# Eight results on one engine: the last products of a graph network in a new order

### Which function is being tuned?

```python
h = jnp.maximum(_layernorm(x, axis=-1), 0.0)
x = x + _L0_gnn_ref(h, adj, W1, b1, W2, b2, W3, b3)
h = jnp.maximum(_layernorm(x, axis=-1), 0.0)
# _L1_gnn_ref:
q, k = jnp.split(h @ Wqk, 2, axis=-1)
v = h @ Wv
agg = jnp.einsum('bij,bjd->bid', adj, k * mask[:, :, None])
w = inv_scale * mask * jnp.einsum('bid,bid->bi', q, agg)
x = x + jax.nn.softmax(w, axis=1)[:, :, None] * v
```

### What does the change do?

VectorE makes the results of all eight graphs with the operation that it had used for six. `scale_v` of ScalarE and `add_v` of GpSimd are gone, with their semaphores. The products v now come in the order of graphs 3, 2, 1, 0, 4, 5, 7, 6 (before 4, 3, 1, 0, 2, 5, 7, 6), graphs 3, 2 and 4 in the banks 4, 7 and 6, and VectorE makes the results in that order. The stores go out as pair 1, pair 0, and graphs 4, 5, 7, 6 (before graph 4, pair 1, graph 5, pair 0, graphs 7, 6).

```diff
--- before.py
+++ after.py
@@ -24,7 +24,6 @@
 CORES = 8
 EPS = 1e-5
 BANKS = 8
-EARLY_PAIRS = 1
 BY_CHUNK = {"o1": (0, 1, 2, 3), "o2": (0, 1, 2, 3)}
 WHOLE_IN_PSUM = {"o1": (2, 3), "o2": (3,)}
 T_BY_GRAPH = (2,)
@@ -39,20 +38,20 @@
 
 
 STORE_ORDER = """
-graph:4 pair:1 graph:5 pair:0 graph:7 graph:6
+pair:1 pair:0 graph:4 graph:5 graph:7 graph:6
 """
 SP_ORDER = """
 x:0 x:1 first:0 adj:1 weight:w1 weight:w2 x:3 adj:3 weight:w3 x:2 adj:2 qk:0 qk:1 b3:0 weight:wv
 """
 PE_ORDER = """
 warm:12 zT:0/5 zT:1/7 o1:0/2 o1:1/4 s2:0/3 s2:1/1 zT:3/0 o2:0/2 o2:1/7 o1:3/1 zT:2/4 s3:0/0 s2:3/6 x1:0/2 o1:2/5 o2:3/1 s3:1/2 s2:2/4 x1:1/5 s3:3/2 o2:2/1 m:0/5 h2T:0/6 x1:3/4 m:1 h2T:1/1 s3:2/3 agg:0/2 agg:1/0 x1:2/7 h2T:3/6 t:0/5 t:1/4 t:3/2 h2T:2/0 agg:3/3 agg:2/4 tg:4/7
-tg:5/5 v:4/6 turn_w:0/2 v:3/7 v:1/5 v_open:0 turn_p:0/0 v:0/1 v:2/4 v:5/3 v:7/5 v:6/1
+tg:5/5 v:3/4 turn_w:0/2 v:2/7 v:1/5 v_open:0 turn_p:0/0 v:0/1 v:4/6 v:5/3 v:7/5 v:6/1
 """
 ACT_ORDER = """
 center:0 zT_hi:0 w_hi:w2 zT_hi:1 o1:0 w_hi:w3 o1:1 h:3 s2:0 aT_hi:2 s2:1 zT_hi:3 h:2 o2:0 o2_hi:1 qk_hi:0 o1:3 o1_hi:3
 o2:1 s3_hi:0 aT_hi:3 zT_hi:2 qk_hi:1 s2:3 o1_hi:2 o1:2 o2_hi:3 s3_hi:1 o2:3 h2:0 s2:2 h2m_hi:0 s3_hi:3 o2:2 h2:1
 h2m_hi:1 h2T_hi:0 h2T_hi:1 s3_hi:2 m_hi:0 h2:3 agg:0 agg:1 h2m_hi:3 h2T_hi:3 h2:2 h2m_hi:2 h2T_hi:2 agg:3 agg:2 exp:0
-p_col:0 scale_v:0
+p_col:0
 """
 DVE_ORDER = """
 stats1:0 aggr1:0 stats1:1 minus_mean:0 aggr1:1 scale_aT:0 aT_hi:0 center:1 scale_aT:1 w_hi:w1 w_lo:w1 zT_lo:0 stats1:3
@@ -60,11 +59,11 @@
 w_hi:wv w_lo:wv o2_hi:0 o1_lo:3 s3_lo:0 zT_lo:2 x1:0 o2_lo:1 stats2:0 aggr2:0 o1_lo:2 shift2:0 s3_lo:1 o2_lo:3 x1:1
 stats2:1 aggr2:1 h2m_lo:0 s3_lo:3 shift2:1 o2_hi:2 x1:3 stats2:3 aggr2:3 h2m_lo:1 h2T_lo:0 shift2:3 s3_lo:2 m_lo:0
 x1:2 stats2:2 aggr2:2 h2T_lo:1 weigh:0 shift2:2 h2T_lo:3 weigh:3 weigh:2 weigh:1 h2m_lo:2 h2T_lo:2 weigh:7 weigh:6
-weigh:4 weigh:5 least:0 p_row:0 out:4 out:3 out:2 out:5 out:7 out:6
+weigh:4 weigh:5 least:0 p_row:0 out:3 out:2 out:1 out:0 out:4 out:5 out:7 out:6
 """
 POOL_ORDER = """
 pow1:0 pow1:1 w_lo:w2 pow1:3 pow1:2 aT_lo:2 o2_lo:0 add_b3:0 aT_lo:1 qk_lo:1 add_b3:1 pow2:0 minus_mask:0 add_b3:3
-aT_lo:3 qk_lo:0 pow2:1 o2_lo:2 pow2:3 add_b3:2 h2m:3 pow2:2 h2m_lo:3 add_v:0
+aT_lo:3 qk_lo:0 pow2:1 o2_lo:2 pow2:3 add_b3:2 h2m:3 pow2:2 h2m_lo:3
 """
 
 
@@ -235,8 +234,7 @@
         w_col_made, w_turned, w_least_made = sem("w_col_made"), sem("w_turned"), sem("w_least_made")
         e_made, e_inv_made, p_row_made = sem("e_made"), sem("e_inv_made"), sem("p_row_made")
         p_turned, p_col_made = sem("p_turned"), sem("p_col_made")
-        v_scaled, early_out_made = sem("v_scaled"), sem("early_out_made")
-        out_made = sems("out_made", range(GB * EARLY_PAIRS, B))
+        out_made = sems("out_made", range(B))
         out_stored = sem("out_stored")
 
         block = ctx.enter_context(nc.Block())
@@ -267,11 +265,8 @@
 
 
             def store_pair(p):
-                if p < EARLY_PAIRS:
-                    sp.wait_ge(early_out_made, on_pool["add_v", p])
-                else:
-                    for g in range(GB):
-                        sp.wait_ge(out_made[GB * p + g], 1)
+                for g in range(GB):
+                    sp.wait_ge(out_made[GB * p + g], 1)
                 sp.dma_start(out[p], x_pair[p][:]).then_inc(out_stored, 16)
 
             def store_graph(n):
@@ -344,14 +339,8 @@
                 pool.wait_ge(h2m_made, on_pool["h2m", p])
                 pool.tensor_tensor(node_lo[p][:], s2[p][:], node_hi[p][:].bitcast(F32), ALU.subtract).then_inc(h2m_lo_made[p], 1)
 
-            def add_v(p):
-
-                pool.wait_ge(v_scaled, p + 1)
-                pool.tensor_tensor(x_pair[p][:], x_pair[p][:], agg[p][:], ALU.add).then_inc(early_out_made, 1)
-
             step = {"minus_mask": negate_mask, "w_lo": weight_low, "qk_lo": qk_low, "pow1": lambda p: power(1, p), "pow2": lambda p:
-                    power(2, p), "add_b3": add_b3, "aT_lo": aT_low, "o2_lo": o2_low, "h2m": h2m_whole, "h2m_lo": h2m_low, "add_v":
-                    add_v}
+                    power(2, p), "add_b3": add_b3, "aT_lo": aT_low, "o2_lo": o2_low, "h2m": h2m_whole, "h2m_lo": h2m_low}
             for name, at in steps_of(POOL_ORDER):
                 step[name](at)
 
@@ -453,17 +442,7 @@
                 act.wait_ge(p_turned, q + 1)
                 nc.scalar.activation(p_col[q][:], ps_pcol(q), ACT.Copy).then_inc(p_col_made, 1)
 
-            def scale_v(p):
-
-                q, first = place[p]
-                act.wait_ge(p_col_made, q + 1)
-                for g in range(GB):
-                    act.wait_ge(v_done, on_pe["v", GB * p + g])
-                    last = nc.scalar.activation(agg[p][:, g], ps_v(GB * p + g), ACT.Copy, scale=p_col[q][:, first + g:first + g + 1])
-                last.then_inc(v_scaled, 1)
-
-            step = {"h": lambda p: normalize(1, p, h, h_made), "h2": lambda p: normalize(2, p, h, h2_made), "center": center,
-                    "scale_v": scale_v, "m_hi": m_high, "qk_hi": qk_high, "zT_hi": zT_high, "o1": o1_whole, "s2": s2_whole, "o2":
+            step = {"h": lambda p: normalize(1, p, h, h_made), "h2": lambda p: normalize(2, p, h, h2_made), "center": center, "m_hi": m_high, "qk_hi": qk_high, "zT_hi": zT_high, "o1": o1_whole, "s2": s2_whole, "o2":
                     o2_whole, "s3_hi": s3_high, "h2m_hi": h2m_high, "h2T_hi": h2T_high, "agg": agg_whole, "exp": exponential,
                     "p_col": p_column, "o1_hi": o1_high, "o2_hi": o2_high, "aT_hi": aT_high, "w_hi": weight_high}
             for name, at in steps_of(ACT_ORDER):
@@ -645,7 +624,7 @@
                     "x1": lambda p: (x1_made, on_dve["x1", p]), "h2T": lambda p: (h2T_lo_made, on_dve["h2T_lo", p]), "t": lambda p: (w_col_made, max(on_dve["weigh", GB * p + g] for g in range(GB))),
                     "tg": lambda n: (w_col_made, on_dve["weigh", n]),
                     "agg": lambda p: (agg_made, on_act["agg", p]), "turn_w": lambda q: (e_made, q + 1),
-                    "v": lambda n: (v_scaled, n // GB + 1) if n < GB * EARLY_PAIRS else (out_made[n], 1),
+                    "v": lambda n: (out_made[n], 1),
                     "turn_p": lambda q: (p_col_made, q + 1)}
             in_bank = {}
```

### What did one profiled run look like?

How to read it: one execution, slowest core, us unless ns; L and a number is a source line. 1 busy time by engine, 2 the same in 40 slices (tenths; PEclk the granted TensorE clock), 3 DMA queues, 4 the chain that set the end, 5 groups by cost and what they waited for, 6 DMA issues and landing times.

```text
span 56.9 us, 1173 instructions; the slowest of 8 cores (55.4 to 56.9 us)
## 1 busy us (share of the span) xinstructions
PE 52.1 (92%) x395; PEld 47.2 (83%) x395; DVE 41.1 (72%) x130; ACT 36.3 (64%) x78; POOL 24.7 (43%) x31
## 2 busy tenths in 40 slices
PE   1999789999999999999999999999999999999900
PEld 0343177899999999999999999999999998989800
DVE  2039294999999903699778997998999897336630
ACT  4400604769969999965999979969949780315000
POOL 4004500553046099369999656494585000002600
PEclk9999999999999999999999999999999999999999
DMA  0596979995200000000000000000000000002484
GB/s 0 153 298 116 283 240 321 341 261 214 85 6 12 0 0 0 0 0 0 6 0 0 0 12 0 0 0 0 0 0 0 0 0 0 12 0 91 177 329 141
DMA packets 3029, 4.40 MB, mean 77 GB/s; under 512 B 336, under 2 KB 1488, under 8 KB 3024
## 3 DMA queue, kind: packets, MB, share of 16 engines
q1 hardware_dynamic: 3024, 4.33, 25.1%
HBM read 3.28 MB, written 1.05 MB: 76 GB/s over the span
## 4 chain that ended last, share of the span: by engine, by line
PE 78%; DMA 12%; SPq 3%; DVE 2%; issue 1%; DVEq 0%
PE psum L670 65%; DMA w_raw<-in_w 12%; PE psum L759 6%; PE psum L710 3%; PE psum L794 3%; SPq L247 1%; DVE x_pair L628 1%; DVE w_hi L482 1%; SPq L253 1%; SPq L250 1%; PE psum L850 0%; PE psum L856 0%; DVEq L627 0%
## 5 line engine op out<-in xcount | busy, mean ns | idle before, releaser
L314 POOL TENSOR_TENSOR rstd<-mv,minus_half 128x2 f32<-128x2 f32 x8 | 6.2, 776 | 9.7 <-DVE mv L507 9.7
L498 DVE BATCH_NORM_STATS2 stats<-x_pair 128x6 f32<-128x256 f32 x16 | 6.0, 416 | 2.6 <-DMA x_pair<-in_x 2.5
L364 ACT ACTIVATE h<-x_pair,shift,rstd 128x256 f32<-128x256 f32 x12 | 6.6, 598 | 0.9 <-DVE shift L514 0.7
L682 PE MATMUL psum<-zeros 128*128 128x512 bf16 x12 | 5.3, 632 | 1.2 <-DVE zeros L474 1.2
L326 POOL TENSOR_TENSOR x_pair<-x_pair,b_all 128x512 f32<-128x512 f32 x4 | 5.6, 1406 | 0.1
L670 PE MATMUL psum<-w_hi,feat_hi 128*128 128x256 f32 x32 | 5.4, 290 | 0.0
L670 PE MATMUL psum<-w_hi,feat_lo 128*128 128x256 f32 x32 | 5.1, 283 | 0.0
L670 PE MATMUL psum<-w_lo,feat_hi 128*128 128x256 f32 x32 | 5.1, 283 | 0.0
L350 POOL TENSOR_TENSOR x_pair<-x_pair,agg 128x512 f32<-128x512 f32 x1 | 1.3, 1296 | 8.8 <-ACT agg L462 8.8
L682 PEld LDWEIGHTS psum<-zeros 128*128 128x128 bf16 x12 | 1.7, 145 | 3.9 <-issue 2.7
L670 PEld LDWEIGHTS psum<-w_lo,feat_hi 128*128 128x128 f32 x32 | 4.4, 191 | 0.0
(11 more groups left out here) (108 smaller groups left out, 150.8 us busy)
## 6 DMA issues: line engine op xcount, KB each, us to landing
x_pair<-in_x SPq DMA_DIRECT2D x4, 256.0 KB, 5.3
w_raw<-in_w SPq DMA_DIRECT2D x3, 256.0 KB, 6.8
qk<-in_qkT SPq DMA_DIRECT2D x2, 256.0 KB, 8.3
out<-x_pair SPq DMA_DIRECT2D x4, 128.0 KB, 1.8
out<-x_pair SPq DMA_DIRECT2D x2, 256.0 KB, 2.1
aT<-in_adjT SPq DMA_DIRECT2D x3, 128.0 KB, 7.0
wv_raw<-in_wv SPq DMA_DIRECT2D x1, 256.0 KB, 8.1
first<-in_first SPq DMA_DIRECT2D x1, 134.0 KB, 5.2
```

Of the source, the lines that this page charges most:

```text
L314: pool.tensor_tensor(rstd[p][:], mv[p][:, :, 1], minus_half[:], ALU.pow).then_inc(rstd_made[layer], 1)
L364: nc.scalar.activation(dst[p][:, g], x_pair[p][:, g], ACT.Relu, bias=shift[p][:, g:g + 1], scale=rstd[p][:, g:g + 1]).then_inc(made, 1)
L498: last = nc.vector.bn_stats(stats[p][:, g, 0:6], x_pair[p][:, g, :])
L682: nc.tensor.matmul(psum[:, BANKS - 1, :], zeros[:, 0:P], zeros[:], start=True, stop=True)
```

### How fast was the old version?

| what | value |
|---|---|
| time, median of 3 runs | 58.48 us (58.48 to 58.95) |
| the profiled execution, its own time | 58.66 us |
| its span (first to last instruction, slowest core) | 56.9 us |
| spans of the 8 cores | 55.4 to 56.9 us |
| TensorE busy | 52.1 us (92%) |
| VectorE busy | 41.1 us (72%) |
| ScalarE busy | 36.3 us (64%) |
| GpSimd busy | 24.7 us (43%) |
| chain that ended last | TensorE 78%, DMA 12%, VectorE 2% |

### What was predicted before the run?

The prediction took TensorE, and behind it the stores, to set the pace where the change acts. With the compute end unmoved and the last store landing sooner, 58.48 - 0.3 = 58.2 us, range 57.75 to 58.7 us.

### Did it help?

Run time went down by 0.57%.

The changed kernel took 58.42 us (median of 20 runs) and the kernel before 58.75 us (20 runs taken beside it); the ratio is 0.9943, with a 95% interval of 0.9918 to 0.9969. Measured once more on another occasion the ratio was 0.9957 (0.9922 to 0.9993). The medians are of all runs; the ratios leave out runs in which a die of four cores was disturbed, and those over 1.5% above the fastest of their kernel.

What follows compares the result with a forecast made beforehand.

Steps and rivals of the forecast that it cites:

- The end of the compute doesn't move: At the end of the compute: the last result keeps its start at 54.19 us and its end at 54.67 us.
- VectorE has room for eight results: On VectorE before graph 7's result: six results in a row from 50.79 us end at about 53.43 us.
- The stores leave earlier: In the store queue: pair 1 leaves at about 51.75 us instead of 52.54, pair 0 at 52.65 instead of 53.64.
- The last store lands 0.2 to 0.4 us sooner: At the kernel's end: the last store meets a shorter queue, pair 0's store having left earlier; gain 0.2 to 0.4 us.
- The sum, -0.3 us: Whole kernel: 58.48 us before, less 0.3 us for the last store's earlier landing, gives 58.2 us.
- The other side: End of compute: VectorE slips, frees a bank after 52.48 us, last two v and stores shift by 0.3 us: 58.8 us.

### Why was the prediction right, and where its steps missed?

The main cause: the store of pair 0, 256 KB, leaves about a microsecond earlier, so that the DMA engines are through with it and idle before they come to the last store's data. The last store's data end 1.34 us after its issue in place of 1.43, it lands after 1.81 us in place of 1.97, and the tail, the time from the last result's start to the end of the span, falls from 2.87 to 2.70 us (means of eight cores; 0.16 us before rounding). With that one store put back behind those of graphs 4 and 5 and nothing else changed, this stretch is 2.88 us again, and the time is that of the kernel before (ratio 0.9987, 0.9946 to 1.0027) in place of 0.9943 (0.9918 to 0.9969). The mean span of the median core says the same: 0.23 us less than before with the change (standard error 0.06), 0.04 us more with that store put back (0.08). Only 0.09 of the 0.16 us is the earlier data, the same on every core; the rest lies between the last data and the landing, where cores of one kernel differ by 0.3 us, and no run shows whether it belongs to the change.

- **The end of the compute doesn't move.** Right. From the softmax column to the start of the last result it is 3.61 us before, after and in every experiment. The two helpers' work on ScalarE and GpSimd was off the path: with about the same amount of it kept beside the path, the tail was 2.66 us, against 2.71 us for the change in the same round.
- **VectorE has room for eight results.** Right, with a term mis-sized. I took 0.44 us for each (0.88 / 2), 2.64 us for six, which left 0.04 us before result 7. Six took 2.45 us: the second of a row starts 0.40 us after the first (0.88 - 0.48), and only the last one needs its full 0.48. The margin was thus about 0.2 us, and it had no effect on the sum.
- **The stores leave earlier.** Right: from the first result, pair 1 after 0.90 us in place of 1.76, pair 0 after about 1.7 in place of 2.85. Graph 5 also leaves a trifle later (0.1 us), where I had only graph 4.
- **The last store lands 0.2 to 0.4 us sooner.** The direction was right, the size under the lower end: 0.16 us on average, from nothing (cores 2, 4 and 5) to 0.4 us (core 1), 0.3 us on core 0. The step that missed was to size the gain by the landings of all six stores of a core, 1.7 to 2.4 us. The 2.4 us were the store before the last (graph 7); the last one had 2.0 us on that core, so only 0.3 us stood above the 1.7 us of an undisturbed store, and core 0 was one of the longer ones.
- **The sum, -0.3 us.** Measured -0.33 us, and -0.25 us in a second measurement (ratio 0.9957 of 58.23). The tail explains about 0.16 us. That is at the edge of the first interval (0.18 to 0.48 us) and well inside the second (0.04 to 0.45 us); the median core gave 0.23 us, with a standard error of 0.06. So about 0.1 us of the measured gain stays without a cause, and that the sum fits may be in part luck, as its one term came out at about half. The 58.2 us themselves stood on a median of 3 runs, 58.48 us; in 20 runs the kernel before took 58.75 us.
- **The other side.** I feared that the last v would wait for a bank freed late by VectorE. It didn't happen: the chain has the same 28 matmuls in 3.55 us.

What I had not said is how much the two parts need each other. VectorE alone with the old orders is slower, ratio 1.0054 (1.0023 to 1.0085): pair 1 leaves 0.3 us later, since two more results stand ahead of its own. The new orders alone, with GpSimd still finishing pair 0, are slower too, 1.0103 (1.006 to 1.0145): four stores wait in the list behind pair 0 and go out one every 0.48 us. Only both together make pair 0 early enough to be stored early.

The Trainium skill, page "DMA: Bandwidth & Descriptors", section "Anatomy of one DMA — SWDGE (gpsimd) path", gives a fixed cost of about 2.0 us for a transfer issued from GpSimd, plus its bytes at 436 GB/s, and says that most of the fixed part is the wait for the write to be confirmed. By that formula 128 KB would take 2.3 us, as an estimate. The stores here, issued from SyncE, landed after 1.7 us when undisturbed; the measurement decides, and the form of the rule agrees, a large part besides the data: in the changed kernel the last store's data take about 0.5 us of that 1.7 us on core 0. The split is another in this trace: about 0.8 us pass between the issue and the first data, and 0.37 us between the last data and the landing.

### What carries over to other kernels?

At the end of a kernel, count the bytes in flight when the last store is issued. A large store that can leave well before the last results costs nothing that could be measured here (the last data end at the same time with and without it); the same store just ahead of the last ones costs them a queue, and one that waits in the issuing list for a slow helper holds up all that are ready behind it. Look up the landing of the very last store on every core, not the longest one of a core: what it has above an undisturbed store is the most that a better order can give back. Compare when its data end, too, as that scatters by a few hundredths of a microsecond from core to core and the landing by 0.3 us.

### What did the runs show of the hardware?

Where stores that are ready stand in one list, SyncE issues them 0.48 us apart (128 KB each): four in 1.93 us. A last store of 128 KB that meets idle DMA engines has its first data about 0.8 us after its issue, its last data after 1.32 to 1.36 us, and lands after 1.66 to 2.00 us (the changed kernel twice, with the helpers' work beside it, and without the pairs' stores).

With 256 KB more shortly ahead of it the last store's data ended only 0.09 us later (kernel before) to 0.15 us later (pair 0's store put back), far less than the 0.7 us that those bytes need at the 378 to 389 GB/s measured on the eight cores of the kernel before. My estimate of the reason: the 0.8 us in which even an undisturbed store moves no data hide most of the queue. Between the last data and the landing 0.34 to 0.67 us passed in these kernels, on cores of one execution with the same DMA picture too; what sets that, the traces don't tell.
